# Attention: the place of the sums among a step's scores, and the pace at which the units of the row maxima are placed

## The chip, the cores and the metric

One core of a Trainium2 chip runs the whole program. The metric is device microseconds (us) of one execution; lower is better. PE is TensorE (PEld its weight loads), DVE VectorE, ACT ScalarE, POOL GpSimd, SP the engine that issues most DMAs.

## The reference, cut to what matters

A transformer block with modulated layer norms, on x of 4 x 1024 x 512: causal attention with 16 heads of 32, then a gated MLP. The part that is changed computes

```python
h = _layernorm(x) * (1 + ca) + sa
q, k, v = split_heads(h @ Wq.T), split_heads(h @ Wk.T), split_heads(h @ Wv.T)
q, k = _rope(q), _rope(k)
scores = einsum('bhqd,bhkd->bhqk', q, k) / sqrt(32)
attn = softmax(where(causal, scores, -inf))
ctx = einsum('bhqk,bhkd->bhqd', attn, v)
```

All of it is float32.

## The kernel before, in words

The program runs in four stages: project (layer norm, q, k, v), attend, merge (output product, second layer norm) and mlp. Only `attend` is touched.

**Groups.** `attend` works on 16 groups, four batches by four groups of HG = 4 heads. Batch 0 is written out, batches 1 and 2 are one hardware loop whose body holds four groups, and batch 3 is written out again. The last group of all is called the final group.

**Steps.** A group has NS = 12 steps. Step s is a chunk c of 512 queries and a block j of 128 keys: steps 0 to 3 are chunk 0, steps 4 to 11 chunk 1. A step on the diagonal (0 to 3 and 8 to 11) is narrower: 512, 384, 256 and 128 queries. For each step PE computes four **scores**, one per head, transposed (keys by queries, L952). ACT turns each into probabilities with one exponential (`exps`, L1109), POOL masks the diagonal block (L1151), and PE then computes the **values** (`values`, L968: probabilities times v, four matmuls that use 32 columns of the array each) and the **sums** (`sums`, L984: ones times probabilities, the same shape of matmul) for the denominators. The sums of steps 4 to 6 and of 9 and 10 aren't taken by PE one by one: POOL and DVE add those probabilities (L1172, L1041) and PE sums their total at the end of the group. `SUMS[s]` therefore names work for PE in turns 1, 2, 3, 4, 8 and 9 and after turn 11 alone.

**Order within a step.** PE runs ahead by a step: in turn s it issues the scores of step s + 1, the values of step s - 1 and the sums of step s - 1. The list `ORDER` says in which order: 0 to 3 are the four scores, HG stands for the values and HG + 1 for the sums.

**Ring of scores.** Scores are written into `trans`, a ring of RING = 3 PSUM banks. A score waits until the exponential three scores before it is done (L951). So in one step score 0 waits for exponential 1 of the step before, score 1 for exponential 2, score 2 for exponential 3, and score 3 for exponential 0 of its own step.

**Evacuation.** When chunk 0 ends, ACT copies its values and its sums out of PSUM (`evacuate`, L1117, two copies). That stands in ACT's program behind the four exponentials of step 5, and the first values of chunk 1 (step 4, issued in turn 5) wait for the first of these copies (L962).

**Row maxima.** For the softmax's shift PE computes, one group ahead, the scores in the other orientation: 38 **units** (L116, some with a mask product, L122), each into one of three PSUM banks, each read by a maximum on DVE (L131); a unit waits for the maximum three units before it. After the last unit DVE merges the maxima, PE turns them (L137, below "the turn"), DVE negates and splits them, and two DMAs put them beside q for the next group's scores.

**Planner.** Where in the steps a unit goes is decided when the program is built, by `plan()`: it walks through the parts of `ORDER`, adds up estimated PE time in ns, and behind a part places the next unit if a bank is free by its estimate of DVE and if the estimated time has come to PACE times the unit's number. `SLOTS` and `TURN_AT` are its result. The final group has no units.

Of the kernel before, what the change touches and what calls it, by code (L numbers as in the profile page):

```python
# [35 lines left out]
HG = 4  # L36
# [723 lines left out]
def attend(nc, top, to_come, x, woT, gates, q_d, k_d, v_d, ctx_d):  # L760
# [15 lines left out]
    RECIPROCAL = {4: 600, 6: 150, 8: 600}  # L776
    UNITS, NU = top.UNITS, top.NU

    ORDER = (0, 1, HG, 2, 3, HG + 1)
    PARTS = len(ORDER)  # L780
    PACE = 780
    RING = 3
    BUFS = 4

# [8 lines left out]
    def width(s):  # L793

        return TILE if s is None else TILE - max(0, STEPS[s][1] * P - STEPS[s][0] * TILE)

    def plan():
# [6 lines left out]
        for at in range(PARTS * NS):  # L804
            s, part = divmod(at, PARTS)
            if ORDER[part] < HG:
                now += width((s + 1) % NS) * 0.42 + 50
            else:
                now += sum(width(of) for of in (SUMS[s] if ORDER[part] > HG else [s - 1] if s else [])) * 1.9 + 60
            while done < len(UNITS) and free[-top.CR_UNIT] <= now and now >= PACE * done:  # L810
                _, heads, t, e, keys = UNITS[done]
# [11 lines left out]
    with ExitStack() as ctx:  # L823
# [117 lines left out]
        def _(pe):  # L941
# [47 lines left out]
            def group(b, g, first, last):  # L989
                following = (b, g + 1) if g + 1 < NG else (b + 1, 0)  # L990
                final = last and g == NG - 1
                for s in range(NS):

                    for at, part in enumerate(ORDER):
                        if part == HG:
# [435 lines left out]
def product_order():  # L1431

    order = []
    for j in range(NJ + 1):
        for which, of in ((1, j), (4, j - 1), (2, j), (3, j - 1), (6, j), (5, j), (7, j)):
            if 0 <= of < NJ and (which in (3, 4) or of == j):
                order.append((which, of))
    return order


class Feed:
# [10 lines left out]

    ORDER = product_order()
    COUNT = {what: n + 1 for n, what in enumerate(ORDER)}
    PRODUCTS = len(ORDER)
# [533 lines left out]
def block_program(nc, x, wqT, wkT, wvT, woT, w_guT, w_downT, cT, wmod, cos, sin, ident, mask, out):  # L1989
    def scratch(name, shape):  # L1990
        return nc.dram_tensor(name, shape, F32).ap()

    q_d = [scratch(f"q_{part}", [B * D, S]) for part in ("hi", "lo")]
    k_d = [scratch(f"k_{part}", [B * D, S]) for part in ("hi", "lo")]
    v_d = scratch("v", [B * 2 * S, D // 2])
    ctx_d = scratch("ctx", [B * D, S])
    h_d = scratch("h", [NT * P, KT * TILE])
    x1_d = scratch("x1", [T, D])
    gates = scratch("gates", [B, 2, D])
    with nc.sbuf_tensor("modc", [P, 4, B, KT], F32) as modc, ExitStack() as feed_ctx:  # L2000
        with nc.sbuf_tensor("mlp_third", [P, 2, TILE], F32) as third, nc.sbuf_tensor("mlp_hidden", [P, NJ, 2, TILE], F32) as hidden:
            pass
        with nc.psum_tensor("mlp_banks", [P, 8, TILE], F32) as banks:
            pass
        with ExitStack() as ctx:
            top = RowMaxima(nc, ctx)
            project(nc, top, x, (wqT, wkT, wvT), cT, wmod, cos, sin, ident, mask, q_d, k_d, v_d, gates, modc)
            to_come = ForMerge(nc, ctx, top)
            attend(nc, top, to_come, x, woT, gates, q_d, k_d, v_d, ctx_d)
            feed = Feed(nc, feed_ctx, h_d, w_guT, third, hidden)  # L2010
            merge(nc, top, to_come, banks, feed, x, ctx_d, x1_d, h_d, modc)
        mlp(nc, banks, feed, w_downT, gates, x1_d, out)
# [32 lines left out]
```

## Time and profile before

| | us |
|---|---|
| three runs, median (lowest to highest) | 2065.03 (2061.34 to 2068.54) |
| the profiled execution | 2065.6 |
| span of its trace | 2063.8 |
| attend's first score to its last sums | 324.8 to 971 |

Engines' busy shares over the whole span: PE 97%, PEld 71%, DVE 60%, ACT 46%, POOL 51%. The clock granted to PE is full in nearly every slice of the page. A matmul's end in the trace is modelled and overlaps the next one, so the distance from one start to the next is read here, and not the length of a row.

### The profile page before, as it was taken

The page shows a single profiled execution, that of the slowest core. Times are in us where ns is not written, and L with a number is a line of the kernel's source. Part 1 is how long each engine was busy: PE and PEld are TensorE (multiplying, and loading weights), DVE is VectorE, ACT ScalarE, POOL GpSimd, SP SyncE. Part 2 cuts the span into 40 slices and gives each one's busy share as a digit, 9 for nine tenths or more (in the row PEclk, how much of TensorE's full clock was granted, in tenths as well). Part 3 has the DMA queues.
Part 4 walks back from the last instruction along what each step waited for, and adds up shares of the span by engine and source line. Part 5 has one row for each costly group of instructions (what it writes and reads, how often), then busy time and mean ns, then how long its engine had stood idle before and what let it go on. Part 6 is the DMA issues. An engine that isn't in the chain of part 4 may idle for free. (4 is left out here: it accounts for less than half of the span.)

```text
span 2063.8 us, 31635 instructions
## 1 busy us (share of the span) xinstructions
PE 1998.5 (97%) x10676; PEld 1464.0 (71%) x10676; DVE 1230.0 (60%) x1907; ACT 954.1 (46%) x1770; POOL 1049.0 (51%) x768
## 2 busy tenths in 40 slices
PE   7999998999998999999988999999999999999998
PEld 6788875455554555554776888888888888888886
DVE  7675765777775777774663555545555546545522
ACT  3222214556554556566555554354533554445522
POOL 4675653334433354354685456744476445654524
PEclk9999999999998999999999999999999999999999
DMA  8545559455355344411663212412133221422113
GB/s 298 206 176 199 176 172 235 94 131 117 84 122 122 76 95 94 124 53 62 247 243 102 77 41 82 133 62 77 52 89 112 81 58 54 134 82 67 42 46 107
DMA packets 166761, 238.64 MB, mean 116 GB/s; under 512 B 8624, under 2 KB 100048, under 8 KB 162768
## 3 DMA queue, kind: packets, MB, share of 16 engines
q1 hardware_dynamic: 161264, 229.27, 37.9%
q10 hardware_dynamic: 5344, 7.37, 1.1%
q8 instruction: 91, 1.49, 0.3%
q14 instruction: 62, 0.51, 0.1%
HBM read 162.67 MB, written 73.42 MB: 114 GB/s over the span
## 5 line engine op out<-in xcount | busy, mean ns | idle before, releaser
L1109 ACT ACTIVATE attend_probs<-attend_trans 128x512 f32<-128x512 f32 (+3 forms) x768 | 336.2, 492 | 270.8 <-PE attend_trans L952 267.8
L131 DVE TENSOR_REDUCE top_maxima<-attend_score 128x1 f32<-128x384 f32 (+3 forms) x330 | 197.0, 633 | 102.4 <-PE attend_score L122 102.2
L1151 POOL TENSOR_SCALAR_AFFINE_SELECT attend_probs<-attend_probs 128x512 f32<-128x512 f32 x128 | 81.3, 635 | 278.0 <-ACT attend_probs L1109 277.9
L131 DVE TENSOR_REDUCE top_first<-attend_score 128x1 f32<-128x512 f32 x240 | 155.6, 685 | 36.2 <-PE attend_score L116 35.4
L968 PE MATMUL attend_acc<-attend_probs,attend_vs 128*32 128x512 f32 (+3 forms) x1536 | 165.2, 502 | 1.1 <-POOL attend_probs L1151 0.7
L1662 PE MATMUL mlp_banks<-feed_rows_h,feed_w1h 128*128 128x512 f32 x448 | 138.4, 390 | 5.0 <-PEq L1196 2.4
L1569 POOL TENSOR_TENSOR feed_w1l<-mlp_sums,feed_w1h 128x768 fp32r<-128x768 f32 (+1 forms) x62 | 81.7, 1318 | 120.7 <-ACT feed_w1h L1563 120.7
L1569 POOL TENSOR_TENSOR feed_w0l<-mlp_sums,feed_w0h 128x768 fp32r<-128x768 f32 (+1 forms) x62 | 80.1, 1291 | 123.3 <-ACT feed_w0h L1563 123.3
L1662 PE MATMUL mlp_banks<-feed_rows_h,feed_w0h 128*128 128x512 f32 x448 | 138.8, 391 | 2.6 <-ACT mlp_hidden L1671 1.4
L1662 PE MATMUL mlp_banks<-feed_rows_l,feed_w1h 128*128 128x512 f32 x448 | 138.4, 390 | 0.0
L1662 PE MATMUL mlp_banks<-feed_rows_h,feed_w1l 128*128 128x512 f32 x448 | 138.3, 390 | 0.0
L1662 PE MATMUL mlp_banks<-feed_rows_l,feed_w0h 128*128 128x512 f32 x448 | 138.3, 390 | 0.0
L1662 PE MATMUL mlp_banks<-feed_rows_h,feed_w0l 128*128 128x512 f32 x448 | 137.8, 389 | 0.0
L1172 POOL TENSOR_TENSOR top_v_out<-attend_probs 128x2048 f32<-128x2048 f32 x16 | 73.5, 4593 | 96.6 <-ACT attend_probs L1109 96.6
L1897 DVE TENSOR_TENSOR mlp_third<-mlp_banks,mlp_third 128x512 f32<-128x512 f32 x64 | 44.2, 691 | 121.7 <-ACT mlp_third L1671 121.7
L1820 ACT ACTIVATE mlp_hidden<-mlp_hidden 128x512 f32<-128x512 f32 x64 | 40.4, 632 | 134.9 <-DVE mlp_hidden L1893 134.9
L469 POOL TENSOR_TENSOR project_r_lo<-project_r,project_r_hi 128x1024 fp32r<-128x1024 f32 x32 | 78.9, 2465 | 44.4 <-ACT project_r_hi L510 44.4
L1662 PEld LDWEIGHTS mlp_banks<-feed_rows_h,feed_w1h 128*128 128x128 f32 x448 | 83.8, 188 | 23.2 <-issue 4.8
L1795 PE MATMUL mlp_banks<-mlp_wd1h,mlp_hid1h 128*128 128x512 f32 x256 | 99.9, 390 | 0.3 <-POOL mlp_wd1l L1958 0.3
L1795 PE MATMUL mlp_banks<-mlp_wd1l,mlp_hid1h 128*128 128x512 f32 x256 | 99.6, 389 | 0.0
L1795 PE MATMUL mlp_banks<-mlp_wd1h,mlp_hid1l 128*128 128x512 f32 x256 | 99.6, 389 | 0.0
L1795 PE MATMUL mlp_banks<-mlp_wd0h,mlp_hid0h 128*128 128x512 f32 x256 | 99.6, 389 | 0.0
(234 smaller groups left out, 4976.3 us busy)
## 6 DMA issues: line engine op xcount, KB each, us to landing
feed_raw<-w_guT SPq DMA_DIRECT2D x62, 512.0 KB, 4.3
mlp_wd_raw<-w_downT SPq DMA_DIRECT2D x64, 256.0 KB, 2.7
project_xt<-x SPq DMA_DIRECT2D x8, 1024.0 KB, 6.6
q_hi<-project_r_hi SPq DMA_DIRECT2D x16, 512.0 KB, 2.8
q_lo<-project_r_lo SPq DMA_DIRECT2D x16, 512.0 KB, 3.7
k_hi<-project_r_hi SPq DMA_DIRECT2D x16, 512.0 KB, 2.8
k_lo<-project_r_lo SPq DMA_DIRECT2D x16, 512.0 KB, 3.7
v<-top_v_out SPq DMA_DIRECT2D x32, 256.0 KB, 3.8
```

Source lines behind the costliest of these rows:

```text
L131: self.nc.vector.reduce_max(to, scored, AX.X).then_inc(self.unit_read, 1)
L469: nc.gpsimd.tensor_tensor(r_lo[n % 2][:], r[n % 2][:], raw(r_hi[n % 2][:]), ALU.subtract).then_inc(r_lo_done, 1)
L968: last = nc.tensor.matmul(acc[i * DK:(i + 1) * DK, 0, off:], vs[g][:, j, i * DK:(i + 1) * DK], probs[s % BUFS][:, i, off:], start=j == 0, ...
L1109: nc.scalar.activation(probs[s % BUFS][:, i, off:], trans[:, (s * HG + i) % RING, off:], ACT.Exp, scale=SCALE).then_inc(exp_done, 1)
L1151: nc.gpsimd.affine_select(block_, block_, [[0, HG], [1, P]], ALU.is_ge, 0.0, base=0, channel_multiplier=-1).then_inc(masked, 1)
L1172: nc.gpsimd.tensor_tensor(total[:], so_far[:], probs[s % BUFS][:], ALU.add).then_inc(added, 1)
L1569: self.nc.gpsimd.tensor_tensor(lo, source, raw(hi), ALU.subtract).then_inc(self.w_lo_done, 1)
L1662: last = self.nc.tensor.matmul(banks[:, j % 2 * 3 + bank], self.w[j % 2][ws][:, w_at, k], self.rows[hs][:, rows_at, k], start=which in (1, ...
L1795: last = nc.tensor.matmul(banks[:, s], hid_s[j % 2][hs][:, s // SUB, s % SUB * P:(s % SUB + 1) * P], wd[j % 2][ws][:], start=j == 0 and on ...
L1820: nc.scalar.activation(hidden[:, j, 0], hidden[:, j, 0], ACT.Silu).then_inc(silu1_done, 1)
L1897: nc.vector.tensor_tensor(third[:, j % 2], banks[:, j % 2 * 3 + 2], third[:, j % 2], ALU.add).then_inc(up2, 1)
```

## The change

The sums are moved ahead of scores 2 and 3, so that in turn s + 1 scores 0 and 1 are issued directly after scores 2 and 3 of turn s. PACE falls from 780 to 735, which lets the planner place units earlier and closer together. Both lists go through `plan()`, so most units move.

```diff
-    ORDER = (0, 1, HG, 2, 3, HG + 1)
+    ORDER = (0, 1, HG, HG + 1, 2, 3)
     PARTS = len(ORDER)
-    PACE = 780
+    PACE = 735
     RING = 3
     BUFS = 4
```

## Rows read from the trace of the kernel before

**Rows 1.** Busy time and clock of two stretches of attend: PE, PEld, DVE, ACT, POOL.

```profile
444.00:484.00 40.00, 40.00 (x286) 21.65 (x290) 29.84 (x51) 23.18 (x54) 17.28 (x13) 1.00 0.47 107
644.00:684.00 40.00, 31.75 (x183) 17.82 (x179) 18.29 (x30) 13.94 (x32) 6.97 (x8) 0.70 0.48 108
```

**Rows 2.** Timeline of PE, the turn of two groups, four groups apart (start, length).

```profile
443.92 0.28 PE L137 MATMUL attend_score<-top_ident,top_maxima 128*32 128x128 f32 x1
...
600.90 0.28 PE L137 MATMUL attend_score<-top_ident,top_maxima 128*32 128x128 f32 x1
```

**Rows 3.** Timeline of PE, turns 8 to 11 of one group.

```profile
481.69 0.57 PE L952 MATMUL attend_trans<-attend_qs,attend_ks 98*128 98x384 f32 x2
482.19 1.06 PE L984 MATMUL attend_acc<-attend_probs,attend_ones 128*32 128x512 f32 x8
...
484.64 0.50 PE L952 MATMUL attend_trans<-attend_qs,attend_ks 98*128 98x256 f32 x2
485.08 1.07 PE L984 MATMUL attend_acc<-attend_probs,attend_ones 128*32 128x512 f32 x8
486.07 0.44 PE L952 MATMUL attend_trans<-attend_qs,attend_ks 98*128 98x128 f32 x2
...
487.23 0.44 PE L952 MATMUL attend_trans<-attend_qs,attend_ks 98*128 98x128 f32 x2
487.50 0.91 PE L952 MATMUL attend_trans<-top_q,top_k 98*128 98x512 f32 x2
```

**Rows 4.** Timeline of PE, two sums in a row at a group's end.

```profile
450.54 1.04 PE L984 MATMUL attend_acc<-top_v_out,attend_ones 128*32 128x512 f32 x8
451.40 0.40 PE L984 MATMUL attend_acc<-attend_probs,attend_ones 128*32 128x128 f32 x8
```

**Rows 5.** Timeline of PE, turns 6 and 7: four scores with units between.

```profile
475.25 0.68 PE L952 MATMUL attend_trans<-attend_qs,attend_ks 98*128 98x512 f32 x2
...
476.00 0.39 PE L952 MATMUL attend_trans<-attend_qs,attend_ks 98*128 98x512 f32 x1
476.23 0.40 PE L116 MATMUL attend_score<-top_k,top_q 96*128 96x512 f32 x1
476.47 0.42 PE L952 MATMUL attend_trans<-attend_qs,attend_ks 98*128 98x512 f32 x1
```

**Rows 6.** Timeline of PE's weight loads, with the idle time before and its releaser.

```profile
476.38 0.19 PEld L952 LDWEIGHTS attend_trans<-attend_qs,attend_ks 98*128 98x128 f32 x1 [0.18 <-ACT attend_probs L1109]
...
487.92 0.19 PEld L952 LDWEIGHTS attend_trans<-top_q,top_k 98*128 98x128 f32 x1 [0.28 <-ACT attend_probs L1109]
```

**Rows 7.** Timeline of ACT: exponentials that found ACT idle, and the evacuation.

```profile
469.14 1.08 ACT L1117 ACTIVATE attend_out<-attend_acc 128x512 f32<-128x512 f32 x2
...
475.73 2.07 ACT L1109 ACTIVATE attend_probs<-attend_trans 128x512 f32<-128x512 f32 x4 [1.32 <-PE attend_trans L952]
...
482.12 0.87 ACT L1109 ACTIVATE attend_probs<-attend_trans 128x384 f32<-128x384 f32 x2 [1.25 <-PE attend_trans L952]
...
485.07 0.66 ACT L1109 ACTIVATE attend_probs<-attend_trans 128x256 f32<-128x256 f32 x2 [0.69 <-PE attend_trans L952]
```

**Rows 8.** Groups of ACT by line and shape, 400 to 640 us: count, busy, mean ns.

```profile
L1109 ACT ACTIVATE attend_probs<-attend_trans 128x512 f32<-128x512 f32 x146 | 80.0, 599 | 44.1 <-PE attend_trans L952 43.8
L1109 ACT ACTIVATE attend_probs<-attend_trans 128x384 f32<-128x384 f32 x52 | 22.8, 493 | 9.6 <-PE attend_trans L952 9.3
L1109 ACT ACTIVATE attend_probs<-attend_trans 128x256 f32<-128x256 f32 x48 | 15.8, 382 | 16.7 <-PE attend_trans L952 16.7
```

**Rows 9.** Timeline of PE, the last score of step 5 in turn 4.

```profile
468.21 0.40 PE L952 MATMUL attend_trans<-attend_qs,attend_ks 98*128 98x512 f32 x1
```

**Rows 10.** Timeline of PE, the final group, which has no units.

```profile
953.43 1.07 PE L968 MATMUL attend_acc<-attend_probs,attend_vs 128*32 128x512 f32 x8 [0.43 <-ACT attend_out L1117]
...
957.33 1.70 PE L952 MATMUL attend_trans<-attend_qs,attend_ks 98*128 98x512 f32 x4
958.95 1.07 PE L968 MATMUL attend_acc<-attend_probs,attend_vs 128*32 128x512 f32 x8
```

**Rows 11.** Timeline of DVE: three maxima back to back.

```profile
471.69 1.89 DVE L131 TENSOR_REDUCE top_first<-attend_score 128x1 f32<-128x512 f32 x3 [0.84 <-PE attend_score L116]
```

## The prediction

> **What bounds the kernel now.** I read the busy time by stretches first: in the middle of attend PE is busy for all of its 40 us, with DVE at 75% and ACT at 58% [rows 1]. So in this stage time is PE's own issue time plus whatever PE waits, and the length of a group is the measure: from turn to turn four groups take 600.90 - 443.92 = 156.98 us, 39.25 each [rows 2]. Then I read PE's starts in order, since a busy PE hides short waits. There the reader is to see three things.
>
> First, the plain price of a score or a unit: a 512-wide one keeps PE for 476.23 - 476.00 = 0.23 us [rows 5]; I scale that by width, 0.18 for 384 and 0.12 for 256. Two 128-wide ones behind values, hence with the 0.10 derived next, take 487.50 - 487.23 = 0.27, so 0.09 each [rows 3].
>
> Second, the price of changing between 128-column matmuls and the 32-column ones of values and sums. Two 256-wide scores between values and sums take 0.44 (484.64 to 485.08), 0.20 more than 2 x 0.12: 0.10 for the first after, 0.10 for the last before [rows 3]. And 512-wide sums followed by scores take 486.07 - 485.08 = 0.99 [rows 3], but followed by more sums 451.40 - 450.54 = 0.86 [rows 4]: a tail of 0.13. A pair of changes that falls away is worth 0.33 us.
>
> Third, the time from a score to the bank that its exponential frees. Score 2 of step 7 starts at 475.25 [rows 5], its exponential at 475.73 [rows 7], which lasts 0.60 [rows 8]; the next weights load begins at 476.38 [rows 6] and the score that waited at 476.47 [rows 5]. That is 1.22 us for 512 queries, of which 0.14 lies behind the exponential's end. For 384: 482.12 - 481.69 = 0.43 [rows 3, 7] + 0.49 [rows 8] + 0.14 = 1.06. For 256: 0.43 (485.07 - 484.64) + 0.38 + 0.14 = 0.95 [rows 3, 7, 8]. I call this the release.
>
> Score 1 of a step waits for exponential 2 of the step before, by the ring of three. If scores 2, 3, 0, 1 stand in a row, PE covers only three scores, about 0.6 us, of a release of 1 us or more. In the old order sums (up to 1 us) or units lie between. One place has four in a row already: from turn 10 to turn 11, where the load of score 1 idles 0.28 us for ACT although its two first scores are only 128 wide [rows 6].
>
> **The change part by part.** Nothing is added or removed: the same 38 units, 48 scores, values and sums, and the same DMAs. Only places move, and they follow from the planner's arithmetic (lines 797 to 818). With the new order and pace the units behind each part, as score 0, score 1, values, sums, score 2, score 3, become: turn 0: 0 | 1 | - | - | 2 | 3. Turn 1: - | - | 4 5 6 | 7 8 | 9 | -. Turn 2: - | 10 | 11 12 | 13 | 14 | -. Turn 3: - | 15 16 | 17 | 18 | 19 | -. Turn 4: 20 | 21 | 22 | - | 23 | -. Turn 5: 24 | 25 | 26 27 | - | 28 | -. Turn 6: 29 | 30 | 31 32 | - | 33 | -. Turn 7: 34 | 35 | 36 37 | - | - | -. Turns 8 to 11 have none, and the turn stands behind the values of turn 8. In the old plan units 36 and 37 stood in turn 8 and the turn behind its sums.
>
> *The changes saved.* In turns 1 to 4 units still stand between values and sums, and turns 5 to 7, 10 and 11 have no sums. In turn 8 the turn stands between them. Only in turn 9 do the sums really follow at once: 0.33 saved per group. Whether the turn, itself 32 columns wide, breaks the row in turn 8 no row shows: 0 to another 0.33. I take 0, since the cost of a turn followed by 128-column work has been paid there before too.
>
> The rows give a pair of changes as 0.33 us. The Trainium skill, TensorEngine Tiling (Array Packing), Key Properties, says that changing the tiling mode drains the engine; by that rule alone the change would only save, at every place where two such blocks come together.
>
> *The new waits of scores.* Lead is what PE does from the start of score 2 to when it wants score 1 of the next step; the first score behind values or sums carries 0.10.
> - Turn 7 to 8: 0.23 + 0.23 + 0.18 = 0.64, release 1.22: wait 0.58. The old plan had units 34 and 35 here.
> - Turn 8 to 9: 0.28 + 0.18 + 0.12 = 0.58, release 1.06: 0.48. Sums lay here.
> - Turn 9 to 10: 0.22 + 0.12 + 0.09 = 0.43, release 0.95: 0.52. Sums lay here.
> - Turn 1 to 2: unit 9 with its mask helps, 0.12 + 0.32 + 0.12 + 0.09 = 0.65, release 0.95: 0.30.
> - Turn 2 to 3: 128 wide with unit 14 between; no row of mine prices that release, so at most 0.1.
> - The other borders keep one unit on each side of score 3, five or more pieces of 0.23, which is 1.15 or more against 1.22: nothing, as at 476.47 where such a row just fits [rows 5].
>
> Behind each waiting score stand that turn's values, sums and units on PE's queue; ACT then waits for scores and DVE for units, but neither has a wait of its own added that the next group doesn't see as the same 2 us.
>
> *The evacuation.* Before, score 3 of step 5 started at 468.21 [rows 9] and the first copy at 469.14 [rows 7], 0.93 later. With the copy's 0.60 (taken like an exponential of that shape [rows 8]) and 0.14 the values of step 4 may start 1.67 after that score. The sums used to fill that time. Now score 3, two scores and units 24 and 25 fill 0.23 x 4 + 0.33 = 1.25: wait 0.42. The final group shows this wait bare: 0.43 for the same copy [rows 10].
>
> *DVE.* Three maxima back to back take 1.89, 0.60 apart [rows 11]. The 38 need 23 us of 39, and over turns 1 to 7 five units a turn at 0.60 is 3.0 us, where one block of values, four scores and five units alone keep PE 0.99 + 9 x 0.23 + 0.20 = 3.26. Turn 1 is the tightest: three maxima at about 0.47, three at 0.60 and the three reciprocal pieces (of about 1.65 together, by their likeness to maxima) make 4.9 us, and PE takes 0.48 of scores, 2 x 0.99 of values and sums, 1.8 of six units with masks and 0.40 of changes, 4.7. It has its slack in turn 2, so I take 0, up to 0.5 a group.
>
> *Sum.* 0.58 + 0.48 + 0.52 + 0.30 + 0.10 + 0.42 = 2.40 of waits, less 0.33, less about 0.1 of waits of units and scores that the old places had: 1.97 us for a group. There are 15 groups with units. In one of them, after the loop jumps back, the clock is low for a stretch (mean 0.70) [rows 1], in which PE is too slow to outrun ACT: I leave its 0.40 of turns 1 to 3 out. 15 x 1.97 - 0.40 = 29.2. The final group has no units, so all six pairs of sums do join values: 6 x 0.33 = 2.0 saved. Against that, its scores wait at borders 2, 3, 4, 5, 9 and 10, where the old order had sums: four 512-wide scores there took 958.95 - 957.33 = 1.62 [rows 10], and would take 0.33 + 0.23 + 0.23 + 0.33 = 1.12, so 0.5 at each of the six, less in the narrow ones: 2.7. Net +0.7. Together +30 us.
>
> The profiled execution took 2065.6 (span 2063.8); the median of the runs shown is 2065.0. So 2095.
>
> **Bounds.** The turn joining (-0.33) and a release 0.1 shorter at five places (-0.5) give 1.15 a group; a release 0.1 longer (+0.5, a score right behind sums may start its columns later than its row says) and DVE's 0.5 give 2.97. Ends far apart; I take the middle, as each piece has a row. Unlikely to fall together: own range 2083 to 2107.
>
> **The rivals.**
> - *The waits are hidden, the changes saved (faster).* If a bank is free within 0.6 us of its score, PE never waits in the row of four. Then 15 x 0.43 + 2.0 = 8.5 is gained, 2057; with the turn joined too, 2052. For it: ACT is only 58% busy. Against it: the release is a latency, not a load, and 0.28 at turn 11 [rows 6]. It decides below a release of 0.64. Chance 0.10. The rule of the Trainium skill named above (TensorEngine Tiling (Array Packing), Key Properties), taken alone, points to this case.
> - *Half of each wait is hidden*, because weights of the values load while PE waits or the planner's slack swallows it: 1.2 - 0.43 = 0.77 a group, +12, 2077. Chance 0.12.
> - *DVE becomes the bound.* If unit 12 finds its bank late, one maximum of 0.60 is added at each of turns 1 and 2: 1.2 a group, +18 on the forecast, 2113. For it: turn 1's 4.9 against 4.7. Against it: turn 2 has slack again. Chance 0.08.
> - *The forecast*, 2083 to 2107: chance 0.70.
>
> **How the numbers follow.** 0.3%, 6 us, is about what a measurement of this kernel can tell from no change. The range 2074 to 2108 holds the forecast and most of the second rival and leaves out the first and third, 0.18. Faster is 0.07 and 0.03 of the same comes from the first rival (part of its gain eaten), 0.02 of the same from the second, the rest is slower: 0.88.
>
> **What would show it.** In the profile after, group length from turn to turn should be 41.2 us. Weight loads of score 1 should idle for ACT at the borders to turns 8, 9 and 10, about 0.5 each, and the first values of chunk 1 for the evacuation, 0.4. Only turn 9 (and all six in the final group) should show 512-wide values at 0.86. No unit should wait for DVE while PE stands. I am wrong if the group stays at 39 us with these idle times there, which would mean that they lie beside other work.

## The result and the profile after

The changed kernel takes 2098.08 us (median of 4 runs, 2087.99 to 2104.97) against 2064.15 for the kernel before beside it (2061.34 to 2068.54): a ratio of 1.0157, 95% interval 1.0127 to 1.0188. It is slower by 34 us. 2095 was forecast. The profiled execution is the quickest of the four, 2087.99 (span 2086.2, against 2063.8 before), so what its trace has to account for is 22.4 us and not 34.

The stretches of the changed kernel's trace: busy time of PE, PEld, DVE, ACT and POOL, granted clock, DMA share, GB/s. They answer to [rows 1].

```profile
447.00:488.00 41.00, 39.89 (x283) 21.74 (x279) 29.66 (x49) 22.38 (x52) 16.91 (x12) 1.00 0.46 104
...
665.00:670.00 5.00, 3.34 (x14) 3.13 (x15) 2.08 (x3) 1.47 (x3) 0.00 (x0) 0.58 1.08 231
...
675.00:680.00 5.00, 5.00 (x34) 2.81 (x26) 3.06 (x7) 0.87 (x4) 0.00 (x0) 0.90 0.98 185
...
960.00:965.00 5.00, 3.83 (x19) 1.29 (x19) 2.04 (x4) 2.42 (x7) 2.77 (x3) 0.77 0.90 317
```

In the first row PE is idle for 41.00 - 39.89 = 1.11 us of a group, which it was not before, and the modelled ends of its rows hide some more; DVE and ACT do the same work in a longer time. PE's timeline (start, length, idle time before and what ended it), with the turn of two groups, four groups apart, a later turn on each side of the loop's jump, and rows of turns 4 and 7 to 10, of the jump and of the final group; it answers to [rows 2, 3, 5, 10]:

```profile
447.02 0.28 PE L137 MATMUL attend_score<-top_ident,top_maxima 128*32 128x128 f32 x1
...
475.19 0.62 PE L952 MATMUL attend_trans<-attend_qs,attend_ks 98*128 98x512 f32 x2
476.78 1.07 PE L968 MATMUL attend_acc<-attend_probs,attend_vs 128*32 128x512 f32 x8 [0.25 <-ACT attend_out L1117]
...
485.52 0.85 PE L952 MATMUL attend_trans<-attend_qs,attend_ks 98*128 98x512 f32 x3
486.65 0.44 PE L952 MATMUL attend_trans<-attend_qs,attend_ks 98*128 98x384 f32 x1 [0.28 <-ACT attend_probs L1109]
487.02 1.06 PE L968 MATMUL attend_acc<-attend_probs,attend_vs 128*32 128x512 f32 x8
488.02 0.28 PE L137 MATMUL attend_score<-top_ident,top_maxima 128*32 128x128 f32 x1
488.24 1.06 PE L984 MATMUL attend_acc<-attend_probs,attend_ones 128*32 128x512 f32 x8
489.23 0.73 PE L952 MATMUL attend_trans<-attend_qs,attend_ks 98*128 98x384 f32 x3
...
490.57 1.06 PE L968 MATMUL attend_acc<-attend_probs,attend_vs 128*32 128x512 f32 x8
491.45 1.04 PE L984 MATMUL attend_acc<-attend_probs,attend_ones 128*32 128x512 f32 x8
492.42 0.56 PE L952 MATMUL attend_trans<-attend_qs,attend_ks 98*128 98x256 f32 x3
...
493.54 0.85 PE L968 MATMUL attend_acc<-attend_probs,attend_vs 128*32 128x384 f32 x8
...
610.99 0.28 PE L137 MATMUL attend_score<-top_ident,top_maxima 128*32 128x128 f32 x1
...
651.99 0.28 PE L137 MATMUL attend_score<-top_ident,top_maxima 128*32 128x128 f32 x1
...
665.01 0.44 PE L952 MATMUL attend_trans<-top_q,top_k 98*128 98x384 f32 x1 [2.87 <-issue]
...
703.00 0.28 PE L137 MATMUL attend_score<-top_ident,top_maxima 128*32 128x128 f32 x1
...
955.59 0.92 PE L952 MATMUL attend_trans<-attend_qs,attend_ks 98*128 98x512 f32 x2
...
962.33 1.60 PE L968 MATMUL attend_acc<-attend_probs,attend_vs 128*32 128x512 f32 x8 [0.41 <-POOL attend_probs L1151]
963.62 2.01 PE L984 MATMUL attend_acc<-attend_probs,attend_ones 128*32 128x512 f32 x8
965.56 0.81 PE L952 MATMUL attend_trans<-attend_qs,attend_ks 98*128 98x256 f32 x3
...
995.26 0.96 PE L729 MATMUL out_ps<-wo_h,ct_h 128*128 128x512 f32 x3 [1.83 <-DVE ct_l L1083]
```

PE's weight loads at the same three borders (7 to 8, 8 to 9, 9 to 10), which answer to [rows 6]:

```profile
486.65 0.19 PEld L952 LDWEIGHTS attend_trans<-attend_qs,attend_ks 98*128 98x128 f32 x1 [0.66 <-ACT attend_probs L1109]
...
490.25 0.19 PEld L952 LDWEIGHTS attend_trans<-attend_qs,attend_ks 98*128 98x128 f32 x1 [0.55 <-ACT attend_probs L1109]
...
493.28 0.19 PEld L952 LDWEIGHTS attend_trans<-attend_qs,attend_ks 98*128 98x128 f32 x1 [0.44 <-ACT attend_probs L1109]
```

Of the kernel before, PE's rows at the jump and in the final group:

```profile
640.16 0.28 PE L137 MATMUL attend_score<-top_ident,top_maxima 128*32 128x128 f32 x1
...
696.52 0.28 PE L137 MATMUL attend_score<-top_ident,top_maxima 128*32 128x128 f32 x1
...
936.59 0.92 PE L952 MATMUL attend_trans<-attend_qs,attend_ks 98*128 98x512 f32 x2
...
972.58 0.73 PE L729 MATMUL out_ps<-wo_h,ct_h 128*128 128x512 f32 x2 [1.35 <-DVE ct_l L1083]
```

**Where the 22.4 us are.** Four groups now take 610.99 - 447.02 = 163.97, 41.00 each, 1.75 more than before [rows 2]. Between the first turn and the last lie 14 such distances: 14 x 1.75 = 24.5. The one with the loop's jump in it is 51.01 (651.99 to 703.00), 10.0 above its neighbours; before, it was 56.36 (640.16 to 696.52), 17.1 above. In these two executions that gives 7.1 back. From the last turn to the output product the new kernel takes 46.25 (949.01 to 995.26), the old one 40.30 (932.28 to 972.58): 5.95 more. The first turn comes 0.6 earlier. 24.5 - 7.1 + 5.95 - 0.6 = 22.7.

**Why the median is not 22 higher but 34.** The four executions have granted clocks of 0.992, 0.990, 0.983 and 0.983 over the span, and times of 2087.99, 2091.68, 2104.48 and 2104.97, in that order. Later runs point to the loop's jump for most of this spread.

### The profile page after: what moved, and what is told of

Its sections match the earlier page's. It is cut to its first block and busy times, and to the rows that moved or that the text cites. A ratio compares the mean times of both kernels' runs of the same rounds, so it can differ in the third digit from the quotient of the medians.

```text
span 2086.2 us, 31635 instructions
## 1 busy us (share of the span) xinstructions
PE 2003.5 (96%) x10676; PEld 1469.3 (70%) x10676; DVE 1231.9 (59%) x1907; ACT 946.3 (45%) x1770; POOL 1050.7 (50%) x768
## 5 line engine op out<-in xcount | busy, mean ns | idle before, releaser
L1109 ACT ACTIVATE attend_probs<-attend_trans 128x512 f32<-128x512 f32 (+3 forms) x768 | 329.0, 495 | 300.7 <-PE attend_trans L952 297.1
L1795 PE MATMUL mlp_banks<-mlp_wd0h,mlp_hid0l 128*128 128x512 f32 x256 | 99.6, 389 | 0.0
```

What stands on the lines that cost most here:

```text
L1109: nc.scalar.activation(probs[s % BUFS][:, i, off:], trans[:, (s * HG + i) % RING, off:], ACT.Exp, scale=SCALE).then_inc(exp_done, 1)
L1795: last = nc.tensor.matmul(banks[:, s], hid_s[j % 2][hs][:, s // SUB, s % SUB * P:(s % SUB + 1) * P], wd[j % 2][ws][:], start=j == 0 and on ...
```

## The experiments

The theory is that of the prediction: with scores 2, 3, 0 and 1 in one row, PE outruns the release of the ring's three banks and stands at the borders between turns, and little is saved because few sums really follow their values. The rivals are that DVE paces the denser units, that the lower pace alone costs the time, and, once the spread was seen, that something at the jump does. Diffs are against the changed kernel unless it is said otherwise.

**The order alone (`order_only`).**

```diff
-    PACE = 735
+    PACE = 780
```

> The sums behind the values as in the change, PACE left at 780. If the time goes into rows of four scores that wait for their ring (the theory), the order alone does nearly all of it: a group from turn to turn takes about 41 us (39.25 before, 41.0 with the whole change), and the time is some 27 to 30 us over the kernel before. If the denser units are the cause (the first rival, DVE late), this kernel stays within 6 us of the kernel before.

2085.2 us against 2061.41, ratio 1.0119 (1.0098 to 1.014); a group takes 40.78. The order carries 1.53 of a group's 1.75. The whole time is 24 us over the kernel before, where 27 to 30 were expected.

**The pace alone (`pace_only`).**

```diff
-    ORDER = (0, 1, HG, HG + 1, 2, 3)
+    ORDER = (0, 1, HG, 2, 3, HG + 1)
```

> The old order, PACE at 735. The theory: the sums lie between the scores again, so only the border of turns 7 and 8, or 8 and 9, is left bare where the units now end early: about 0.6 to 0.8 us a group, 10 to 12 us over the kernel before, with no unit waiting for DVE while PE stands. The rival that the denser units are the cause expects most of the change's 34 us here.

2073.59 us, ratio 1.0063 (1.0041 to 1.0086); a group takes 39.97, 0.73 more than before. PE's timeline, the turn of two groups four apart and the border from turn 7 to turn 8:

```profile
446.54 0.28 PE L137 MATMUL attend_score<-top_ident,top_maxima 128*32 128x128 f32 x1
...
483.96 0.85 PE L952 MATMUL attend_trans<-attend_qs,attend_ks 98*128 98x512 f32 x3
485.10 0.44 PE L952 MATMUL attend_trans<-attend_qs,attend_ks 98*128 98x384 f32 x1 [0.28 <-ACT attend_probs L1109]
485.47 1.06 PE L968 MATMUL attend_acc<-attend_probs,attend_vs 128*32 128x512 f32 x8
...
606.40 0.28 PE L137 MATMUL attend_score<-top_ident,top_maxima 128*32 128x128 f32 x1
```

Here the units are as dense as in the changed kernel. If DVE set the pace, this kernel would lose what the changed one loses, and units would wait for their banks. Instead its rows lose 0.59 at one place: from the first of the scores to the values it is 485.47 - 483.96 = 1.51, where 0.23 + 0.23 + 0.18 + 0.28 = 0.92 would do. The sums of step 6, which would stand at this border, are not PE's, so the old order has no cover here either once units 34 and 35 have moved ahead. The two halves, 1.53 and 0.73, add to 2.26 and not to 1.75. They do not share this border: with the order alone, units still lie there, and from the values of turn 7 to those of turn 8 it is 3.47, as in the kernel before (3.48). From values to values the overlap shows between turns 1 and 6, in pieces of up to 0.14; which waits make it isn't shown.

**Units put back at the border from turn 7 to turn 8 (`cover_7_8`).** Units 36 and 37 go behind scores 2 and 3 of turn 7.

```diff
     SLOTS, TURN_AT = plan()
+    SLOTS[7 * PARTS:8 * PARTS] = [[34], [35], [], [], [36], [37]]
```

> The whole change, but units 36 and 37 stand behind scores 2 and 3 of turn 7 instead of behind its values. Nothing else moves. The theory: the wait of score 1 of step 9 (0.58 in each group) is covered and goes, the others stay: a group takes 40.4 us instead of 41.0, about 9 us less than the whole change. If the waits of scores lie beside other work (the rival that half or all of them is hidden), the group stays at 41.0 or gains less than 0.3.

2083.6 us, ratio 1.0117 (1.0095 to 1.0138). PE's timeline, two turns four groups apart and the border:

```profile
445.55 0.28 PE L137 MATMUL attend_score<-top_ident,top_maxima 128*32 128x128 f32 x1
...
484.51 0.57 PE L953 MATMUL attend_trans<-attend_qs,attend_ks 98*128 98x384 f32 x2
485.00 1.06 PE L969 MATMUL attend_acc<-attend_probs,attend_vs 128*32 128x512 f32 x8
...
607.40 0.28 PE L137 MATMUL attend_score<-top_ident,top_maxima 128*32 128x128 f32 x1
```

Scores 0 and 1 now stand in one row with no idle time between, and a group takes 40.46, 0.54 less (lines of this kernel stand one lower). The work is the same, only two units lie elsewhere: the 0.58 of this border is a wait for a bank, and work between hides it.

**The turn moved from between values and sums to behind the sums (`turn_later`).** At the price of a later turn, the sums of turn 8 then follow their values.

```diff
     SLOTS, TURN_AT = plan()
+    TURN_AT = 8 * PARTS + 3
```

> The whole change with the turn behind the sums of turn 8 instead of between its values and sums. In the trace of the change the values start 1.00 before the turn and the sums 0.22 after it. The theory: values and sums of turn 8 then join as in turn 9, 0.13 of tail and about 0.2 of the turn's own place go: a group takes 40.6 us instead of 41.0, some 5 us less. The rival, that a turn of 32 columns doesn't break the row, expects no difference.

2089.33 us, ratio 1.0133 (1.0113 to 1.0152); a group takes 40.67, 0.33 less, about as expected. PE's timeline of turn 8:

```profile
485.54 1.06 PE L969 MATMUL attend_acc<-attend_probs,attend_vs 128*32 128x512 f32 x8
486.42 1.04 PE L985 MATMUL attend_acc<-attend_probs,attend_ones 128*32 128x512 f32 x8
487.39 0.28 PE L137 MATMUL attend_score<-top_ident,top_maxima 128*32 128x128 f32 x1
487.43 0.71 PE L953 MATMUL attend_trans<-attend_qs,attend_ks 98*128 98x384 f32 x3
```

Values to sums is now 0.88, sums to turn 0.97, turn to score 0.04. With the turn between, values to turn was 1.00, turn to sums 0.22, and sums to scores 0.99.

**The evacuation one exponential earlier (`evac_early`).** ACT copies chunk 0 out ahead of the last exponential of step 5, not behind it.

```diff
+                    if s == LAST[0] + 2 and i == HG - 1:
+                        evacuate(b, g, 0)
...
-                if s == LAST[0] + 2:
-                    evacuate(b, g, 0)
```

> The whole change, with the evacuation of chunk 0 ahead of the last exponential of step 5 in ACT's order instead of behind it. The theory: the values of step 4 no longer wait for the copy (0.34 in each group of the change's trace), and no other wait takes its place because the sums of step 3 are done before score 2 of step 5: a group takes 40.6 to 40.7 us instead of 41.0, some 5 us less. If the exponential that is put back by 1.1 us is what the next values wait for, nothing is gained.

2088.25 us (2084.92 to 2096.08), ratio 1.0119 (1.0099 to 1.0139). PE's timeline: scores 3, 0 and 1 ahead of the first values of chunk 1, then the turn on both sides of the jump:

```profile
475.84 0.62 PE L952 MATMUL attend_trans<-attend_qs,attend_ks 98*128 98x512 f32 x2
477.12 1.06 PE L968 MATMUL attend_acc<-attend_probs,attend_vs 128*32 128x512 f32 x8
...
651.05 0.28 PE L137 MATMUL attend_score<-top_ident,top_maxima 128*32 128x128 f32 x1
...
714.74 0.28 PE L137 MATMUL attend_score<-top_ident,top_maxima 128*32 128x128 f32 x1
```

477.12 - 475.84 = 1.28, without a wait; in the changed kernel it was 476.78 - 475.19 = 1.59. A group takes 40.67 here too, 0.33 less. The profiled execution was this kernel's longest, and its distance over the jump is 63.69, not 51. The stretches behind the jump, in the columns of the stretches above, show why:

```profile
665.00:670.00 5.00, 3.14 (x13) 2.96 (x13) 2.08 (x3) 1.45 (x3) 0.00 (x0) 0.50 0.97 205
...
695.00:700.00 5.00, 5.00 (x28) 3.29 (x27) 2.51 (x4) 1.77 (x4) 0.00 (x0) 0.50 0.01 3
...
705.00:710.00 5.00, 5.00 (x29) 3.37 (x28) 4.11 (x8) 3.06 (x6) 4.76 (x2) 1.00 0.00 0
```

PE worked at the lower of its two levels (1.2 GHz) up to about 705, and was busy throughout from 675 on. In the changed kernel's profiled execution the clock was back at 0.90 in the slice from 675 to 680.

**The loop written out.** To take the jump out of the comparison, batches 1 and 2 are written out like 0 and 3, in both kernels.

```diff
-        with engine.Fori(1, B - 1) as b:
+        for b in range(1, B - 1):
```

> The kernel before with the loop over batches 1 and 2 written out, so that nothing jumps back. In its trace the group that holds the jump takes 56.4 us instead of 39.25, 8 us of it idle for no wait that the profile shows and the rest at the low clock (0.50 for about 24 us). The theory: all groups then take 39.25 and 10 to 17 us go: 2045 to 2053 us. If code arrives late in a straight program too, the stall shows up elsewhere and the time stays.

> The changed kernel with the same loop written out. The theory: its groups take 41.0 without exception, the time falls to 2073 to 2079 us, and the executions, which spread from 2088 to 2116 with the loop, lie within 5 us of each other, since only the length of the low clock behind the jump set them apart. Against the kernel before with its loop written out it is 14 x 1.75 plus about 2 for the first and final groups, 26 to 28 us slower. If the change brings the low clock of itself, the spread stays.

The old kernel takes 2050.36 us (2048.72 to 2053.22) written out, ratio 0.9935 (0.9916 to 0.9955), the changed one 2080.49 (2079.06 to 2086.93), ratio 1.0084 (1.0063 to 1.0104). Every distance between turns but the first is then 39.2 in the one and 41.0 in the other (the first is 42.06 and 44.02); none is long. So the change alone costs 30.1, two more than the 26 to 28 expected: 14 x 1.75 = 24.5 between the turns and 5.6 at the ends, where the profiles above have 5.95 - 0.6. The other 4 of the 34 go with the jump. The second kernel came out 1.5 us above what was expected, and its spread, 8 us, above the expected too. Its longest execution, which is the profiled one, has a granted clock of 0.50 in the final group (955 to 960), with no jump anywhere, and 0.83 from 1080 to 1100 and from 1120 to 1140; behind the first output product it takes 1097.7 us, where the changed kernel's profile takes 1090.9. So a part of the spread has another place than the jump.

**The changed kernel again, in five rounds (`after_again`), and once more (`after_third`).** No edit; the question was where an execution of 2100 us or more has its time.

> The changed kernel once more, beside the kernel before on the same chip. A group takes 41.0 us against 39.25, so 14 groups give 24.5 us, the final group and the first some 2 us more: 27 us. The executions of the changed kernel spread from 2088 to 2105 at mean clocks of 0.992 and 0.983, which no group length explains. If the clock is that of the chip, this run spreads the same way; if it was of those executions, they lie within 4 us of 2089.

> The changed kernel as it is, one look, to see where an execution with a low mean clock loses its time. The theory: the groups take 41.0 as ever, and the group with the jump holds all of the rest: 51 us in an execution of 2088 to 2092, some 16 us more in one of 2105.

The five rounds gave 2101.25 us (2089.91 to 2116.34), ratio 1.0199 (1.0163 to 1.0235). By time the executions order themselves by granted clock: 2089.91 at 0.991, 2091.83 at 0.990, 2097.8 at 0.986, 2104.7 at 0.983, 2109.82 at 0.979, 2116.34 at 0.977. The profiled ones took 2091.83 and 2091.34 and have jump distances of 51.24 and 51.39: neither caught a long one, so for the changed kernel itself the place of the low clock was not seen. `evac_early`, one instruction apart from it, is the nearest that was.

**Only where it is covered (`mixed`).** If the theory holds, the sums belong directly behind the values where units lie around the scores, and between the scores where none do. Turns 0 to 7 take the new order, turns 8 to 11 the old one. The places of the units are written down (turn x 6 + part), so that the borders of the new order keep a unit each; the turn's place, 53, is behind the sums of turn 8, and not behind its score 3.

```diff
-    ORDER = (0, 1, HG, HG + 1, 2, 3)
-    PARTS = len(ORDER)
-    PACE = 735
+    ORDERS = [(0, 1, HG, HG + 1, 2, 3)] * 8 + [(0, 1, HG, 2, 3, HG + 1)] * 4
+    PARTS = len(ORDERS[0])
...
-    SLOTS, TURN_AT = plan()
+    PLACE = (0, 3, 4, 5, 6, 10, 10, 10, 12, 16, 18, 19, 19, 22, 22, 24, 25, 25, 28, 29, 30, 31, 33, 34, 34, 36, 37, 39, 40, 41, 42, 43, 45, 46, 48, 48, 49, 51)
+    SLOTS, TURN_AT = [[n for n, at in enumerate(PLACE) if at == slot] for slot in range(PARTS * NS)], 53
...
-                    for at, part in enumerate(ORDER):
+                    for at, part in enumerate(ORDERS[s]):
```

> Turns 0 to 7 in the new order, turns 8 to 11 in the old one, and the units placed by a list written by hand: none between values and sums, one or two behind scores 2, 3, 0 so that no four scores stand bare, the turn behind score 3 of turn 8. The theory: the four changes of shape in turns 1 to 4 are saved (4 x 0.33 = 1.3) and nothing waits but the border of turns 10 and 11: a group takes about 37.8 us, some 20 us less than the kernel before. If the sums right behind the values cost by themselves, whatever stands around them, this kernel is no faster than the kernel before.

2043.43 us (2042.6 to 2044.63), ratio 0.9918 (0.9898 to 0.9938). PE's timeline: two turns four groups apart, and values and sums in turn 1 of a group:

```profile
441.13 0.28 PE L137 MATMUL attend_score<-top_ident,top_maxima 128*32 128x128 f32 x1
...
452.07 1.06 PE L945 MATMUL attend_acc<-attend_probs,attend_vs 128*32 128x512 f32 x8
452.95 1.04 PE L961 MATMUL attend_acc<-attend_probs,attend_ones 128*32 128x512 f32 x8
453.92 0.38 PE L929 MATMUL attend_trans<-attend_qs,attend_ks 98*128 98x256 f32 x1
...
592.73 0.28 PE L137 MATMUL attend_score<-top_ident,top_maxima 128*32 128x128 f32 x1
```

Values to sums is 0.88 and the pair 1.85; a group takes 37.90, 1.35 less than before the change. Four turns of a group have such a pair, turns 1 to 4: 4 x 0.33 = 1.32. So the saving that the change aims at exists at full size where nothing else is given up for it.

**The same with the loop written out (`mixed_unrolled`).**

> The kernel with the mixed order and the list of places, which took 2043 us, with the loop written out as well. The theory: groups of 37.9 without exception; the group with the jump took 49.8, so some 12 us go: 2031 us.

2031.59 us (2031.32 to 2031.98), ratio 0.9845 (0.9821 to 0.9869). As expected, and the best version that ran, some 33 us below the kernel before, with the least spread of all.

## Why the prediction was right, and where it was not

**The borders.** The step that carries the sum held. From the first score of the row to the values behind it, the profile after gives 1.50 at the border 7 to 8 (485.52 to 487.02), 1.34 at 8 to 9 and 1.12 at 9 to 10; unhindered it would be 0.92, 0.80 and 0.62. Waits of 0.58, 0.54 and 0.50, where 0.58, 0.48 and 0.52 were forecast. The idle times of the weight loads, 0.66, 0.55 and 0.44, name ACT each time. `cover_7_8` shows the mechanism and not only the size. The border 1 to 2 was mis-sized, 0.17 for 0.30 (three scores take 0.50 from 464.16 on, where the old kernel's starts price them at 0.33), and 2 to 3 shows none.

**The evacuation.** 1.59 for 1.25, a wait of 0.34, where 0.42 was forecast. `evac_early` takes 0.33 of it away.

**The changes saved.** Turn 9 joins as forecast: 0.88 from values to sums, 1.85 for the pair instead of 2 x 0.99. The Trainium skill, TensorEngine Tiling (Array Packing), Key Properties, has a change of the tiling mode drain the engine; the 0.11 between 0.99 and 0.88 agrees. By that rule alone the change would only have saved, which the borders show it did not.

**The turn in turn 8 was mis-sized.** It was costed at nothing, as a 32-column matmul that either joins the row or leaves things as they were. It breaks the row on both sides, 1.00 and 0.22, and its removal from there is worth 0.33 (`turn_later`). The rows give its shape as 128*32, like that of values and sums, so the shape alone does not tell that it breaks the row; why it does isn't shown.

**The group.** 0.58 + 0.54 + 0.50 + 0.17 + 0.34 = 2.13 of waits, less 0.33 of turn 9, plus 0.17 of the turn (values, turn and sums of turn 8 take 1.00 + 0.22 + 0.99 = 2.21, before 1.00 + 1.00 + 0.04 = 2.04), less the forecast's 0.1 of old waits, which no run prices, is 1.87. Measured is 1.75, forecast was 1.97; about 0.1 isn't placed.

**DVE.** Taken as 0, and rightly: in the stretch from 400 to 640 us no row of PE stands for DVE except one of 0.94 (at 401.33), and `pace_only`, with the same density, loses 0.73 a group, 0.59 of it at its bare border.

**The final group failed.** It was put at +0.7 net. From its first score to the output product it took 35.99 before (936.59 to 972.58) and 39.67 after (955.59 to 995.26), +3.7.

Of this, 1.6 is clock. A joined pair of 512-wide values and sums takes 3.23 (962.33 to 965.56) in place of 1.85, at a granted clock of 0.77 in that stretch, right behind waits of 0.86 for ACT and 0.41 for POOL. In all four profiles of the changed kernel, with the loop and without, the clock falls about here, and the group takes 39.4 to 40.8. In those of `order_only`, `cover_7_8`, `turn_later` and `evac_early` the same pair stands behind the same two waits at the full clock, and the group takes 38.1. So these waits alone do not bring the fall, and its cause stays open.

The other 2.1 is what those four take above the old kernel. The term counted the waits of scores alone and left out two others. The wait for DVE ahead of the output product grows from 1.35 to 1.83, 0.5. Values wait for POOL's mask, 0.41 where there was no wait (962.33) and 0.85 where there was 0.66 (the last values), together 0.6. POOL's rows in the old kernel and in the changed one show where the first comes from:

```profile
938.68 3.22 POOL L1157 TENSOR_TENSOR attend_cn<-attend_out,attend_rec 128x512 f32<-128x512 f32 x1 [0.77 <-DVE attend_rec L1058]
...
958.36 3.23 POOL L1157 TENSOR_TENSOR attend_cn<-attend_out,attend_rec 128x512 f32<-128x512 f32 x1 [1.25 <-DVE attend_rec L1058]
```

The mask stands on POOL behind this normalization of the group before, which starts 2.09 after the final group's first score in the old kernel and 2.77 after it in the changed one. DVE releases it, and DVE's work before it waits for the mask of step 10, which also comes 0.7 later against that score (934.97 and 954.66): the waits at the narrow borders reach the next group through POOL and DVE. `mixed`, with the old order in turns 8 to 11, starts the normalization at 2.10 and does not have the wait. That leaves 1.0 for scores' waits less joined pairs, where 0.7 was forecast. The 2.3 that remain of the 5.95 between the last turn and the output product are no cost of the final group: the turn now stands earlier in its own group.

**The group with the jump failed.** It was taken to cost the same as before, less 0.40. It is 17.1 above its neighbours in the old kernel's profile, 10.0 to 10.4 in three profiles of the changed one, 10.8 to 12.4 in the other five kernels with the loop, of either order, and 23.0 in that of `evac_early`. So nothing shows that the 7.1 given back above is the change's doing. The forecast treated a quantity that moves by more than 10 us as a constant. Without the jump the change costs 30.1, which the +30 meets; with it, 34 and 39 in two measurements. That 30 and 30.1 lie so close is owed to two errors of opposite sign. The 15 groups with units cost 24.5 + 2.3 - 0.6 = 26.2, which is 15 x 1.75 and 3.0 under the forecast 29.2; the final group's 3.7 is 3.0 over its 0.7, about half of that a fall of the clock that no term held.

**The rivals.** Hidden waits and half-hidden waits fall with the rows at the borders; DVE falls with `pace_only`.

## What to carry to other kernels

A ring of n banks covers a consumer's latency only while the work issued between two uses of a bank is longer than that latency; when work is taken out from between, put a price on each border by lead against release, from starts and not from busy time. Joining blocks of one shape is worth its switch (0.33 us a pair here), but only at places where something else still covers the ring: choose the order for each step, not for all. When a program has a loop, write it out once as an experiment: a change of a percent can be swamped by what happens at the jump.

## What the hardware showed that was not expected

**The jump.** Where the loop jumps back, PE stands with no releaser that the profile shows: 2.87 us ahead of the score at 665.01 and 4.31 a little later, 3.66 and 4.58 in the kernel before. The Trainium skill, Runtime: NRT & Kernel Launch, Instruction fetch mechanics, says that a taken branch breaks the sequential prefetch, and that the engine waits when the target has to be fetched; these rows agree, and the kernels with the loop written out have no such stalls and no long group. Behind them the granted clock is 0.50, for about 10 us in the changed kernel's profile, some 24 in that of the kernel before (0.70 over 40 us, [rows 1]) and some 40 in `evac_early`'s, where PE was fully busy for most of that time. Together, writing the loop out is worth 14 us in the old kernel, 12 in `mixed` and 18 to 21 in the changed one. Why the low clock lasts longer in some executions, and more often with the changed order, stays open: no profile caught such an execution of the changed kernel itself.

**A turn of 32 columns is not neutral.** Between values and sums it costs 0.33 us a group, behind the sums it is followed by a score after 0.04.
